# Own queries, other orders in the norms and the first attention, and a first rotary round turned in two halves, in an eight-core two-layer kernel

## Chip, cores and metric

One Trainium2 chip, all eight cores, one launch. The cores don't talk to each other. The time is device microseconds of the slowest core; lower is better.

## The reference, cut to what matters

Two layers over x of four sequences, 512 tokens, 256 features, all in f32:

```python
x = x + gated_linear_attention(layernorm(x))   # 8 heads, chunks of 128 tokens
x = x + golden_experts(layernorm(x))           # 8 experts, F 256, dense, weighted
x = x + rotary_attention(layernorm(x))         # rms_norm inside, 16 heads of 16, causal; returns o @ wo + bo + residual
x = x + top_experts(layernorm(x))              # 16 experts, F 176, top 4 in 2 of 4 groups, and a shared part
# rotary_attention: q = rope(xn @ wq + bq), k = rope(xn @ wk + bk), v = xn @ wv + bv
# out = softmax(causal(q k^T / 4)) @ v
```

## The kernel before, in words

Two cores share a sequence. Both compute the first layer over all 512 tokens (four tiles of 128); from the rotary attention's scores on, each has two tiles of its own (OWN: tiles 0 and 3, or 1 and 2). Keys and values are needed of all tiles, queries of the core's own. Nearly every product is three matmuls (mm3, lines 71 to 73): high part by high, high by low, low by high, of operands that were split in two. Each engine has its own instruction list; semaphores join them. PE is TensorE, DVE VectorE, ACT ScalarE, POOL GpSimd, SP the queue that issues all loads.

**First attention** (linear_attention). TensorE's order is written out: scores(0), the values of tiles 0 and 1, ends_turned (the decayed keys transposed), the values of tiles 2 and 3 (v_psum), scores(1), scores(2), the states' products (kv), scores(3), outputs, variances, projections (from L574 back to the values). scores(n) for n over 1 waits until masked(n - 2) has copied the earlier scores out (L413). ScalarE copies the transposed keys (L299) and the values (L301), loads its table, rounds weight chunks 2 to 7 of the ring (L158), and then squares the outputs (L307) for variances(0) (L550); from it lv (L311), rs, y and its rounding follow, between ScalarE and VectorE, up to the projections. VectorE does masked(0) to masked(2), copies of the states and their sums, and masked(3).

**Experts** (experts). x0 has four tiles, so by_half is true; x1 has two and it is false. The norm: moments (bn_stats, L697), roots (three small steps), normalised (xhat), per half; ScalarE gives the first value of the root; TensorE transposes xhat (L825) and runs keep_clock products (dummies into an unread bank, L80) in its waits. Then routing (folded is L839), and chunk by chunk up (twelve 512-wide matmuls) and down (twelve 256-wide ones, t over four tiles). up(c) waits for the chunk's low part, stream.s["low"], from GpSimd (L164); its high part is ScalarE's (L158). The sum of all chunks is added to x by added (L790), in two parts, once the last down has raised stream.s["used"].

GpSimd's list in x0: low parts of chunks 0 to 7, then split_rotary_weights (load_rotary: high and low part of w, a copy of sel, wo's two parts), then the low parts of chunks 8 to 15.

**Rotary attention** (rotary_attention). Norm as above with two roots, TensorE's transpositions of xr (L1371) between rows of keep_clock. project makes keys (banks 2, 3) and queries (banks 4, 5) of all 512 tokens, the queries' first half ahead of the keys' second; then the values. VectorE's angled (L1249) adds the bias and multiplies with the tables; the query tables are zero outside the own tiles, so qa + qb (L1261) and a sum over two tiles per slot (L1263) pick the own queries. ScalarE and VectorE split the result. Then four rounds of four heads: keys_stacked and queries_stacked spread heads over partitions (L1409, L1410), ScalarE and VectorE copy them (q_stack, L1140 and L1272), scores (L1433) give each head's rows, VectorE takes their maxima (L1282) in the order SCORES and splits them in two (maxima_split, L1293, L1295), TensorE turns them (maxima_turned, L1444), ScalarE turns rows of heads 0 and 1 and VectorE of heads 2 and 3 into q_stack (L1146, L1300), keys (L1457) in the order KEYS, exps, weighted (L1471), sums and inverses. In the first round VectorE also adds the value bias (L1330) to the values, and ScalarE's query copy waits for VectorE's.

## Time and profile before

| what | us |
|---|---|
| median of three runs | 253.49 (252.67 to 253.5) |
| the profiled execution's own time | 252.16 |
| span of its slowest core, core 1 | 250.0 |
| spans of the eight cores | 247.7 to 250.0 |
| PE busy in the span | 230.7 (92%) |
| DVE, ACT, POOL busy | 160.8, 126.5, 117.6 |
| shares of the chain that ended last | PE 71%, DVE 16%, ACT 5%, DMA 2% |

A row of a timeline gives start, duration, engine, line of the kernel, operation, out<-in, shapes and count; behind it, in brackets, the idle time of that engine before it and what ended it. "busy" of PE includes the dummy products. Times start with the span. The clock is a share of TensorE's full 2.4 GHz.

### The profile page before, as it was taken

What the parts mean: (1) busy time and instruction counts of PE and PEld (TensorE: products, weight loads), DVE (VectorE), ACT (ScalarE), POOL (GpSimd) and SP (SyncE); (2) the same over time, 40 slices, a digit from 0 to 9 for tenths busy, and PEclk for the clock granted to TensorE, in tenths of its full rate; (3) what the DMA queues carried; (4) which work ended last, traced back from release to release, by engine and by line L of the source; (5) the groups of instructions that cost most, each with busy time, mean ns of one, the idle gap of its engine ahead of it and who ended that gap; (6) DMA issues with size and microseconds to landing.
All of it is one profiled execution on the core that took longest, in us unless ns stands there. A gap on an engine that the chain in (4) does not pass through costs nothing.

```text
span 250.0 us, 4614 instructions; the slowest of 8 cores (247.7 to 250.0 us)
## 1 busy us (share of the span) xinstructions
PE 230.7 (92%) x1650; PEld 185.0 (74%) x1650; DVE 160.8 (64%) x439; ACT 126.5 (51%) x251; POOL 117.6 (47%) x137
## 2 busy tenths in 40 slices
PE   7798998699999999999899999998978989999994
PEld 2587865487788888898579445564746989999983
DVE  2779777749673635356778778883385976555572
ACT  2579863243444444425351347757624547666341
POOL 7319860200997353549400358405331259998200
PEclk9799999799999999999999999999999999999998
DMA  5889000880023242427600000000029704660001
GB/s 144 265 275 305 30 3 0 272 243 3 0 63 126 67 126 66 127 63 185 195 0 0 0 3 1 0 4 1 3 67 260 242 1 125 185 191 9 3 0 42
DMA packets 10166, 23.07 MB, mean 92 GB/s; under 512 B 2080, under 2 KB 3616, under 8 KB 10016
## 3 DMA queue, kind: packets, MB, share of 16 engines
q1 hardware_dynamic: 10144, 22.79, 30.6%
q8 instruction: 13, 0.21, 0.3%
q14 instruction: 9, 0.07, 0.1%
HBM read 22.52 MB, written 0.26 MB: 91 GB/s over the span
## 4 chain that ended last, share of the span: by engine, by line
PE 71%; DVE 16%; ACT 5%; issue 3%; DMA 2%; POOL 1%; SPq 1%; DVEq 0%; ACTq 0%
PE psum L71 17%; PE psum L73 16%; PE psum L72 16%; PE psum L80 4%; PE psum L1433 3%; DMA con<-in_con 2%; PE psum L1471 2%; PE psum L1457 2%; DVE psum L1282 2%; PE psum L527 2%; DVE x_h_lo L768 1%; PE psum L1460 1%; DVE psum L778 1%; ACT a_q_stack L1140 1%; DVE x_xhat L715 1%
## 5 line engine op out<-in xcount | busy, mean ns | idle before, releaser
L164 POOL TENSOR_TENSOR ring_lo<-ring_raw,ring_hi 128x128 fp32r<-128x128 f32 (+2 forms) x96 | 83.1, 899 | 61.5 <-ACT ring_hi L158 27.8
L71 PE MATMUL psum<-x_xT_hi,ring_hi 128*128 128x256 f32 (+1 forms) x166 | 54.6, 329 | 0.8 <-POOL ring_lo L164 0.7
L72 PE MATMUL psum<-x_xT_lo,ring_hi 128*128 128x256 f32 (+1 forms) x166 | 53.8, 324 | 0.0
L73 PE MATMUL psum<-x_xT_hi,ring_lo 128*128 128x256 f32 (+1 forms) x166 | 53.8, 324 | 0.0
L744 DVE TENSOR_TENSOR x_gat<-psum,x_sil 128x256 f32<-128x256 f32 (+1 forms) x41 | 21.6, 528 | 36.2 <-PE psum L73 35.2
L664 ACT ACTIVATE x_sil<-psum 128x256 f32<-128x256 f32 (+1 forms) x41 | 19.0, 469 | 37.7 <-PE psum L73 37.7
L158 ACT ACTIVATE ring_hi<-ring_raw 128x768 fp32r<-128x768 f32 x41 | 33.9, 846 | 6.4 <-DMA ring_raw<-in_f 6.4
L71 PEld LDWEIGHTS psum<-x_xT_hi,ring_hi 128*128 128x128 f32 x166 | 31.5, 190 | 3.6 <-POOL ring_lo L164 0.9
L73 PEld LDWEIGHTS psum<-x_xT_hi,ring_lo 128*128 128x128 f32 x166 | 31.5, 190 | 2.8
L71 PE MATMUL psum<-ring_hi,x_h_hi 128*128 128x256 f32 x114 | 32.5, 285 | 0.8 <-DVE x_h_lo L768 0.7
L72 PEld LDWEIGHTS psum<-x_xT_lo,ring_hi 128*128 128x128 f32 x166 | 31.5, 190 | 2.2
L72 PE MATMUL psum<-ring_lo,x_h_hi 128*128 128x256 f32 x114 | 31.9, 280 | 0.0
L73 PE MATMUL psum<-ring_hi,x_h_lo 128*128 128x256 f32 x114 | 31.8, 279 | 0.0
L778 DVE TENSOR_TENSOR psum<-psum,x_gat 128x256 f32<-128x256 f32 (+1 forms) x38 | 20.5, 540 | 4.8 <-PE psum L871 2.9
L685 ACT ACTIVATE x_h_hi<-psum 128x256 fp32r<-128x256 f32 (+1 forms) x38 | 18.0, 474 | 10.2 <-DVE psum L778 10.2
L71 PEld LDWEIGHTS psum<-ring_hi,x_h_hi 128*128 128x128 f32 x114 | 21.4, 188 | 2.2 <-DVE x_h_lo L768 1.4
L72 PEld LDWEIGHTS psum<-ring_lo,x_h_hi 128*128 128x128 f32 x114 | 21.4, 188 | 0.5
L768 DVE TENSOR_TENSOR x_h_lo<-psum,x_h_hi 128x256 fp32r<-128x256 f32 (+1 forms) x38 | 20.1, 529 | 2.4 <-ACT x_h_hi L685 2.0
L73 PEld LDWEIGHTS psum<-ring_hi,x_h_lo 128*128 128x128 f32 x114 | 21.4, 188 | 0.0
L80 PE MATMUL psum<-conb 128*128 128x512 bf16 x80 | 20.2, 379 | 0.8 <-DVE x L790 0.8
L1282 DVE CUSTOM_DVE_ANT_0 psum<-psum,conb 128x512 f32<-128x512 f32 (+1 forms) x32 | 17.3, 579 | 2.3 <-PE psum L1433 2.3
L1152 ACT ACTIVATE a_prob<-psum 128x512 f32<-128x512 f32 x24 | 14.3, 599 | 8.0 <-PE psum L1460 7.8
(308 smaller groups left out, 404.9 us busy)
## 6 DMA issues: line engine op xcount, KB each, us to landing
ring_raw<-in_f SPq DMA_DIRECT2D x41, 384.0 KB, 4.0
l_rope<-in_rope SPq DMA_DIRECT2D x1, 1092.5 KB, 9.8
l_w_raw<-in_w SPq DMA_DIRECT2D x1, 768.0 KB, 4.3
con<-in_con SPq DMA_DIRECT2D x1, 528.5 KB, 8.1
x<-in_x SPq DMA_DIRECT2D x2, 256.0 KB, 3.4
a_w_raw<-in_w SPq DMA_DIRECT2D x1, 512.0 KB, 7.7
l_sel_raw<-in_stack SPq DMA_DIRECT2D x1, 512.0 KB, 5.9
l_wo_raw<-in_wo SPq DMA_DIRECT2D x1, 512.0 KB, 7.4
```

Source lines behind the costliest of these rows:

```text
L71: pe.matmul(out, w_hi, x_hi, start=first, stop=False, skip_group_check=True)
L72: pe.matmul(out, w_hi, x_lo, start=False, stop=False, skip_group_check=True)
L73: return pe.matmul(out, w_lo, x_hi, start=False, stop=last, skip_group_check=True)
L80: pe.matmul(unread, left, right, start=True, stop=True, skip_group_check=True)
L158: act.activation(self.of(c).hi[:, :], self.of(c).raw[:, :], ACT.Copy).then_inc(self.s["high"], 1)
L164: last = pool.tensor_tensor(self.of(c).lo[:, part], self.of(c).raw[:, part], self.of(c).hi[:, part].bitcast(f32), ALU.subtract)
L664: act.activation(sil[c % DEEP][:, :], gate_at(c), ACT.Silu).then_inc(s["silu"], 1)
L685: act.activation(h_hi[c % HB][:, :], h_of(c), ACT.Copy).then_inc(s["h_hi"], 1)
L744: dve.tensor_tensor(gat[c % NG][:, :], up_at(c), sil[c % DEEP][:, :], ALU.mult).then_inc(s["gated"], 1)
L768: dve.tensor_tensor(h_lo[c % HB][:, :], h_of(c), h_hi[c % HB][:, :].bitcast(f32), ALU.subtract).then_inc(s["h_lo"], 1)
L778: dve.tensor_tensor(h_of(c), weights, gat[c % NG][:, :], ALU.mult).then_inc(s["scaled"], 1)
L1282: last = dve.tensor_tensor_reduce(score, score, later, 1.0, -BIG, ALU.add, ALU.max, mx[:, slot, h:h + 1])
```

## The change

Queries: w1 gets two blocks of query columns, one for OWN (0, 3) and one for (1, 2), and in each core's copy the block that isn't its own is zero; TensorE multiplies each block with its two tiles and sums both in 256 columns. The query tables shrink to 256 columns; VectorE's two additions become one. The value bias is added by two one-row matmuls (ones by bias, high and low part, split by GpSimd), ScalarE copies the values out, and TensorE's value tiles go behind the queries, between the stacking, and behind scores 1. The first round's queries are stacked twice, into bank 3 for ScalarE and into bank 7 for VectorE. SCORES and KEYS take heads 0 and 1 first; the first round's maxima are split and turned in two halves of heads. In the experts' norm roots(1) covers all tiles where there are two, and TensorE's waits and dummies are reordered; in the rotary norm there are fewer dummies. The first addition behind an experts stage that has two parts waits for half of the last down product (semaphore half). The first attention has scores 1 and 2 ahead of ends_turned and masked(3) ahead of the states.

```diff
-W1QA, W1KA, W1V, W1N = 0, 256, 512, 768
+W1Q, W1KA, W1V, W1N = (0, 256), 512, 768, 1024
...
-        masked(0)
-        masked(1)
-        masked(2)
+        for n in range(NT):
+            masked(n)
...
-        masked(3)
         gated(0)
...
         scores(0)
         pe.wait_ge(s["wv_lo"], 1)
         values(range(CH))
+        scores(1)
+        scores(2)
         ends_turned()
         values(range(CH, NT)).then_inc(s["v_psum"], 1)
-        scores(1)
-        scores(2)
+        scores(3)
...
-        scores(3)
         outputs(0)
...
         moments(0)
         if by_half:
-            roots(0)
+            roots(0, tiles_of(0))
             add_second(dve, 1)
             moments(1)
+            normalised(0)
+            roots(1, tiles_of(1))
         else:
             add_second(dve, 1)
-            roots(0)
-        normalised(0)
-        if not by_half:
             moments(1)
-        roots(1)
+            roots(1, slice(0, tiles))
+            normalised(0)
         normalised(1)
...
+        if part < parts - 1:
+            dve.wait_ge(s["half"], 1)
+        else:
+            dve.wait_ge(stream.s["used"], first_chunk + chunks)
...
+                if c == chunks - 1 and t == HT - 1:
+                    last.then_inc(s["half"], 1)
...
-        for f in range(2):
-            for step in ("stats", "var_eps", "rstd0"):
-                pe.wait_ge(s[step], f + 1)
-                if f == 0 or not by_half:
-                    keep_clock(pe, bank(5), *spare)
-            if f == 1 and by_half:
-                keep_clock(pe, bank(5), *spare, 1)
-            transposed(f)
+        steps = [(step, f, 2) for f in range(2) for step in ("stats", "var_eps", "rstd0")]
+        for step, f, times in steps[:5]:
+            pe.wait_ge(s[step], f + 1)
+            keep_clock(pe, bank(5), *spare, times)
+        transposed(0)
+        pe.wait_ge(s["rstd0"], 2)
+        keep_clock(pe, bank(5), *spare, 1)
+        transposed(1)
...
-SCORES = tuple((1, (h,)) for h in range(HPT)) + ((0, (0, 1)), (0, (2, 3)))
-
-KEYS = ((0, (0, 1)), (0, (2, 3)), (1, (0, 1)), (1, (2, 3)), (2, (0, 1, 2, 3)), (3, (0, 1, 2, 3)))
+SCORES = ((1, (0,)), (1, (1,)), (0, (0, 1)), (1, (2,)), (1, (3,)), (0, (2, 3)))
+
+KEYS = ((0, (0, 1)), (1, (0, 1)), (0, (2, 3)), (1, (2, 3)), (2, (0, 1, 2, 3)), (3, (0, 1, 2, 3)))
...
+TILE_STEP = tuple(slice(a, b + 1, b - a) for a, b in OWN)
...
         def q_stacked(t):
             act.wait_ge(s["qs_psum"], t + 1)
-            if t == 0:
-                act.wait_ge(s["qs_dve"], 1)
             for hh in range(on_act(t)):
-                last = act.activation(q_stack[t % 3][:, hh, :], q_bank(t)[:, 0:TQ], ACT.Copy, scale=head(hh))
+                last = act.activation(q_stack[t % 3][:, hh, :], (bank(3) if t == 0 else q_bank(t))[:, 0:TQ], ACT.Copy, scale=head(hh))
             last.then_inc(s["qs_act"], 1)
...
+        def values(m):
+            act.wait_ge(s["v_psum"], m + 1)
+            act.activation(vs[:, 2 * m:2 * m + 2, :, 0:DH1], v_bank(m).rearrange("p (i h v) -> p i h v", i=2, h=H1), ACT.Copy).then_inc(s["v_sb"], 1)
+
+        act.wait_ge(ready["pad"], 1)
         k_stacked(0)
         q_stacked(0)
+        values(0)
         k_stacked(1)
+        values(1)
...
-        step(dve.tensor_tensor(qa[:, :], qa[:, :], qb[:, :], ALU.add))
-        by_slot = qa[:, :].rearrange("p (s j t) -> p s j t", s=NS, j=per_slot)
-        dve.tensor_tensor(qrot[:, :].rearrange("p (s t) -> p s t", s=NS), by_slot[:, :, 0, :], by_slot[:, :, 1, :], ALU.add).then_inc(s["q_rot"], 1)
+        dve.tensor_tensor(qrot[:, :], qa[:, :], qb[:, :], ALU.add).then_inc(s["q_rot"], 1)
...
-            for hh in range(on_act(t), HPT):
-                last = dve.tensor_scalar(q_stack[t % 3][:, hh, :], q_bank(t)[:, 0:TQ], head(hh), None, ALU.mult)
-            last.then_inc(s["qs_dve"], 1)
+            heads = HPT - on_act(t)
+            dve.tensor_tensor(q_stack[t % 3][:, on_act(t):, :], q_bank(t)[:, 0:TQ].unsqueeze(1).broadcast_to([P, heads, TQ]),
+                              rope[:, R_HEAD + on_act(t):R_HEAD + HPT].unsqueeze(2).broadcast_to([P, heads, TQ]), ALU.mult).then_inc(s["qs_dve"], 1)
...
-        def maxima_split(t):
-
-            parts = [mparts[:, :, :, k] for k in range(TOPS)]
-            dve.wait_ge(s["max"], NU * (t + 1))
+        def maxima_split(t, heads=slice(0, HPT)):
+
+            parts = [mparts[:, :, heads, k] for k in range(TOPS)]
+            first = heads.stop < HPT
+            dve.wait_ge(s["max"], NU * t + (NU // 2 if first else NU))
             dve.wait_ge(ready["pad"], 1)
-            if t >= 1:
-                dve.wait_ge(s["mT_psum"], t)
-            dve.tensor_scalar(parts[0].bitcast(f32r), mx[:, :, :], -1.0, None, ALU.mult).then_inc(s["parts"], 1)
-            dve.wait_ge(s["parts"], TOPS * t + 1)
-            dve.scalar_tensor_tensor(parts[1], mx[:, :, :], -1.0, parts[0], ALU.mult, ALU.subtract).then_inc(s["parts"], 1)
+            if not first:
+                dve.wait_ge(s["mT_psum"], turns_of(t) - 1)
+            dve.tensor_scalar(parts[0].bitcast(f32r), mx[:, :, heads], -1.0, None, ALU.mult).then_inc(s["parts"], 1)
+            dve.wait_ge(s["parts"], 1 if first else parts_of(t) - 1)
+            dve.scalar_tensor_tensor(parts[1], mx[:, :, heads], -1.0, parts[0], ALU.mult, ALU.subtract).then_inc(s["parts"], 1)
...
-        dve.wait_ge(ready["pad"], 1)
-        for m in range(2):
-            dve.wait_ge(s["v_psum"], m + 1)
-            for i in range(2):
-                last = dve.tensor_tensor(vs[:, 2 * m + i, :, 0:DH1], v_bank(m)[:, i * D:(i + 1) * D].rearrange("p (h v) -> p h v", h=H1),
-                                         rows[:, 0:D].rearrange("p (h v) -> p h v", h=H1), ALU.add)
-        last.then_inc(s["v_sb"], 1)
-        for m in range(NU):
+        for m in range(NU // 2):
             maxima(0, m)
-        maxima_split(0)
+        maxima_split(0, slice(0, HPT // 2))
+        for m in range(NU // 2, NU):
+            maxima(0, m)
+        maxima_split(0, slice(HPT // 2, HPT))
...
-            for step, times in (("stats", 3), ("var_eps", 5), ("rstd0", 4)):
+            for step, times in (("stats", 3), ("var_eps", 4), ("rstd0", 3 - 2 * f)):
...
-        project(bank(4), W1QA, of(0))
...
-        project(bank(4), W1QA, of(1)).then_inc(s["q_psum"], 1)
-        project(bank(5), W1QA + P, slice(0, T)).then_inc(s["q_psum"], 1)
-        for i in range(NT):
+
+        own_hi, own_lo = ([xT[:, k, :].rearrange("p (i t) -> p i t", t=P) for k in range(KC)] for xT in (xT_hi, xT_lo))
+        for m in range(2):
+            for o, tiles in enumerate(TILE_STEP):
+                for k in range(KC):
+                    col = W1Q[o] + m * P
+                    last = mm3(pe, bank(4 + m)[:, 0:TQ], w.hi[:, k, col:col + P], w.lo[:, k, col:col + P], own_hi[k][:, tiles, :], own_lo[k][:, tiles, :],
+                               (o, k) == (0, 0), (o, k) == (len(OWN) - 1, KC - 1))
+            last.then_inc(s["q_psum"], 1)
+
+        def values(i):
+            out, tt = v_bank(i // 2)[:, (i % 2) * D:(i % 2 + 1) * D], slice(i * P, (i + 1) * P)
+            pe.matmul(out, ones[:, :], bv_hi[:, :], start=True, stop=False, skip_group_check=True)
+            pe.matmul(out, ones[:, :], bv_lo[:, :], start=False, stop=False, skip_group_check=True)
             for k in range(KC):
-                tt = slice(i * P, (i + 1) * P)
-                last = mm3(pe, v_bank(i // 2)[:, (i % 2) * D:(i % 2 + 1) * D], xT_hi[:, k, tt], xT_lo[:, k, tt],
-                           w.hi[:, k, W1V:W1V + D], w.lo[:, k, W1V:W1V + D], k == 0, k == KC - 1)
+                last = mm3(pe, out, xT_hi[:, k, tt], xT_lo[:, k, tt], w.hi[:, k, W1V:W1V + D], w.lo[:, k, W1V:W1V + D], False, k == KC - 1)
...
+            if t == 0:
+                stacked(t, 0, qrot_hi, qrot_lo, TQ, bank(3))
...
-        def maxima_turned(t):
-            pe.wait_ge(s["parts"], TOPS * (t + 1))
+        def maxima_turned(t, first=False):
+            pe.wait_ge(s["parts"], TOPS if first else parts_of(t))
             if t >= 2:
                 pe.wait_ge(s["recip"], t - 1)
             elif t == 0:
-                pe.wait_ge(s["qs_act"], 1)
+                pe.wait_ge(*((s["qs_dve"], 1) if first else (s["mT"], HPT // 2)))
...
-            if u < 2:
+            if u in (0, 2):
                 pe.wait_ge(s["mT" if u == 0 else "mT_dve"], HPT // 2 * (t + 1))
             if t == 0 and u == 2:
-                pe.wait_ge(s["v_sb"], 1)
+                pe.wait_ge(s["v_sb"], 2)
...
+        pe.wait_ge(ready["bv"], 1)
+        values(0)
+        values(1)
         pe.wait_ge(ready["sel"], 1)
         pe.wait_ge(s["rot_lo"], 1)
-        keep_clock(pe, bank(3), *spare, 4)
+        keys_stacked(0)
+        keep_clock(pe, bank(2), *spare, 1)
         pe.wait_ge(s["rot_lo"], 2)
-        keys_stacked(0)
         queries_stacked(0)
-        keep_clock(pe, bank(3), *spare, 3)
-        pe.wait_ge(s["ks"], 1)
-        keep_clock(pe, bank(3), *spare, 3)
-        pe.wait_ge(s["qs_dve"], 1)
-        keep_clock(pe, bank(3), *spare, 2)
+        values(2)
         for m in range(NU):
             scores(0, m)
-            if m >= 1:
+            if m == 1:
+                values(3)
+                keys_stacked(1)
+            elif m >= 2:
                 keep_clock(pe, bank(4), *spare, 2)
-            if m == 1:
-                keys_stacked(1)
             if m == 3:
                 queries_stacked(1)
+            if m == 4:
+                maxima_turned(0, True)
         scores(1, 0)
         scores(1, 1)
-        keep_clock(pe, bank(4), *spare, 3)
-        maxima_turned(0)
-        keep_clock(pe, bank(4), *spare, 4)
         for t in range(NST):
             more = t < LAST
             keys(t, 0)
+            if t == 0:
+                maxima_turned(0)
...
-            if t >= 2:
-                inverses_spread(t - 2)
             if t + 2 < NST:
                 keys_stacked(t + 2)
             keys(t, 2)
+            if t >= 2:
+                inverses_spread(t - 2)
...
+        pool.wait_ge(s["small"], 48)
+        pool.tensor_copy(ones[:, :], con[0:1, C_TRI:C_TRI + P])
+        pool.tensor_copy(bv_hi[:, :], rows[0:1, 0:D]).then_inc(s["bv_hi"], 1)
+        pool.wait_ge(s["bv_hi"], 1)
+        pool.tensor_tensor(bv_lo[:, :], rows[0:1, 0:D], bv_hi[:, :].bitcast(f32), ALU.subtract).then_inc(s["bv"], 1)
...
-    host["w1"] = by_rows(np.concatenate([even(q), odd(q), even(k), odd(k), a["L1_attn_wv"]], 1))
+    queries = np.concatenate([even(q), odd(q)], 1)
+    w1 = [by_rows(np.concatenate([queries if own == tiles else np.zeros_like(queries) for own in OWN] + [even(k), odd(k), a["L1_attn_wv"]], 1))
+          for tiles in OWN]
```

## Rows read from the trace of the kernel before

**Rows 1.** Cores: span, granted clock.

```profile
core 1: 250.0 us, clock 0.983
...
core 4: 248.6 us, clock 0.992
```

**Rows 2.** Windows, core 1, 52 to 118 us, TensorE: share, instructions, clock.

```profile
52.00:118.00 66.00, 65.89 (x377) 1.00 0.31 90
```

**Rows 3.** Timeline, ScalarE, 24 to 35 us: start, duration, engine, line, what.

```profile
25.62 1.02 ACT L301 ACTIVATE a_v_sb<-psum 128x1024 f32<-128x1024 f32 x1 [0.82 <-PE psum L73]
...
27.96 4.52 ACT L158 ACTIVATE ring_hi<-ring_raw 128x768 fp32r<-128x768 f32 x6
32.38 0.58 ACT L307 ACTIVATE a_sq<-psum 128x512 f32<-128x512 f32 x1
34.26 0.69 ACT L311 ACTIVATE a_lv<-psum,con 128x512 f32<-128x512 f32 x1 [1.30 <-PE psum L550]
```

**Rows 4.** Timeline, TensorE, 25 to 35 us.

```profile
25.51 2.06 PE L527 MATMUL psum<-a_qd,a_kn 64*128 64x128 f32 x32
...
33.09 1.13 PE L550 MATMUL psum<-a_sq,con 128*128 128x256 f32 x4
```

**Rows 5.** Timeline, GpSimd, first attention and first expert stage.

```profile
11.23 0.29 POOL L115 CAST a_wr_hi<-a_wr_raw 128x128 fp32r<-128x128 f32 x1 [0.43 <-DMA a_cols<-in_cols]
...
65.68 1.47 POOL L115 CAST l_w_hi<-l_w_raw 128x1536 fp32r<-128x1536 f32 x1
67.23 3.52 POOL L117 TENSOR_TENSOR l_w_lo<-l_w_raw,l_w_hi 128x1536 fp32r<-128x1536 f32 x1
...
76.02 1.86 POOL L164 TENSOR_TENSOR ring_lo<-ring_raw,ring_hi 128x768 fp32r<-128x768 f32 x1
```

**Rows 6.** Timeline, TensorE, first matmul that needs weight chunk 8.

```profile
78.36 0.39 PE L71 MATMUL psum<-x_xT_hi,ring_hi 128*128 128x512 f32 x1
```

**Rows 7.** Timeline, TensorE, norm of the first experts, core 1.

```profile
45.76 0.66 PE L825 MATMUL psum<-con,x_xhat 128*128 128x128 f32 x4 [1.86 <-DVE x_xhat L715]
...
51.57 1.05 PE L839 MATMUL psum<-con,x_lgT 16*128 16x8 f32 x8
```

**Rows 8.** The same stretch on core 4.

```profile
45.95 0.66 PE L825 MATMUL psum<-con,x_xhat 128*128 128x128 f32 x4 [1.85 <-DVE x_xhat L715]
...
50.58 1.05 PE L839 MATMUL psum<-con,x_lgT 16*128 16x8 f32 x8
```

**Rows 9.** Windows, core 1, TensorE, 47 to 51 us: busy, count, clock.

```profile
47.00:51.00 4.00, 4.00 (x21) 0.57 1.09 340
```

**Rows 10.** Timeline, TensorE, last down product and second norm.

```profile
118.81 0.28 PE L72 MATMUL psum<-ring_lo,x_h_hi 128*128 128x256 f32 x1
...
119.98 0.27 PE L73 MATMUL psum<-ring_hi,x_h_lo 128*128 128x256 f32 x1
...
127.96 0.60 PE L1371 MATMUL psum<-con,a_xr 128*128 128x128 f32 x4
```

**Rows 11.** Timeline, VectorE, rotary attention up to its second round.

```profile
120.36 0.69 DVE L790 TENSOR_TENSOR x<-x,psum 128x512 f32<-128x512 f32 x1 [1.83 <-PE psum L73]
...
131.85 0.75 DVE L1249 SCALAR_TENSOR_TENSOR a_ka<-psum,l_cols,l_rope 128x512 f32<-128x512 f32 x1 [0.86 <-PE psum L73]
...
136.12 0.69 DVE L1261 TENSOR_TENSOR a_qa<-a_qa,a_qb 128x512 f32<-128x512 f32 x1
...
139.25 0.88 DVE L1272 TENSOR_SCALAR a_q_stack<-psum,l_rope 128x256 fp32r<-128x256 f32 x2 [1.06 <-PE psum L1410]
140.04 1.41 DVE L1330 TENSOR_TENSOR l_vs<-psum,l_rows 128x256 f32<-128x256 f32 x4
...
148.65 0.70 DVE L1282 CUSTOM_DVE_ANT_0 psum<-psum,conb 128x512 f32<-128x512 f32 x1
```

**Rows 12.** Timelines, VectorE and TensorE, norm of the second experts.

```profile
186.00 0.42 DVE L697 BATCH_NORM_STATS2 x_st<-xo 128x6 f32<-128x256 f32 x1
...
188.39 0.44 PE L825 MATMUL psum<-con,x_xhat 128*128 128x128 f32 x2 [0.42 <-DVE x_xhat L715]
```

More of the change, by code:

```diff
@@ L1030, in sb @@
         return ctx.enter_context(nc.sbuf_tensor(f"a1_{name}", shape, dt))
-    w, wo, sel, rope, cols, rows, vs, mparts, ready = weights
+    w, wo, sel, rope, cols, rows, (ones, bv_hi, bv_lo), vs, mparts, ready = weights
     st, mv = sb("st", [P, NT, 6]), sb("mv", [P, NT, 2])
@@ L1575, in rotary_attention, with load_rotary @@
     return {"gpsimd": gpsimd, "scalar": scalar, "vector": vector, "tensor": tensor, "added": added}
[L1578 to L1580 removed]
+def load_rotary(nc, outer, between, temporary, kept, con, dram):
+    s = sems(nc, kept, "l1", "small w_in w_hi w wo_in wo_hi wo sel_in sel pad bv_hi bv")
     w, wo = Pair(nc, outer, "l1_w", [P, KC, W1N]), Pair(nc, outer, "l1_wo", [P, NST, D])
@@ L1607, in pads @@
         pool.memset(vs[:, :, :, DH1:DH1 + 1], 1.0).then_inc(s["pad"], 1)
-    return (w, wo, sel, rope, cols, rows, vs, mparts, s), sync, gpsimd, pads
+    return (w, wo, sel, rope, cols, rows, (ones, bv_hi, bv_lo), vs, mparts, s), sync, gpsimd, pads
 def build(nc, dram, out):
@@ L1860 @@
     for core in range(NCORES):
-        own = dict(host, **of_core[core % shares])
+        own = dict(host, **of_core[core % shares], w1=w1[core % shares])
         own["x"] = a["L0_attn_x"][core // shares]
```

45 lines of the change are left out of this document (22 added, 23 removed).

## The prediction

> **What bounds the kernel now.** The profiled execution took 252.16 us, its slowest core's span is 250.0 us; the median of the runs shown is 253.49, 1.33 above it. I make the sum against 252.16 and carry the difference to 253.49. The list of cores comes first: core 1 is the slowest, and core 4, which starts as late, ends 1.4 us earlier at a higher mean clock [rows 1]. The stage windows come next: from 52 to 118 us TensorE is busy all the time, so in the first experts only its own time, or a wait put into it, counts [rows 2]. Around that stage stand three serial stretches: the end of the first attention, the norms, and the start of the rotary attention. There I read the timelines of one engine each and asked what released each step. A difference under 0.5% (1.27 us) can't be told from none.
>
> **First attention: score products ahead of the value projection.** Before, ScalarE copies the values at 25.62, loads a table, rounds six weight chunks and only then squares the first outputs at 32.38; it has no gap there, and the square ends at 32.96 [rows 3]. TensorE starts the variances at 33.09, so the two arrive nearly together [rows 4]. Score products 1 and 2, one block of 2.06 [rows 4], stood behind the values; now they stand before their second half. The values are complete 2.06 plus about 0.1 later (scores 2 also wait for the first masked copy), about 27.9, and ScalarE's whole queue moves with them: the square starts at 34.6. The slack was about 0.1. **+2.2.** What the move wins (masked copy 3 leaves VectorE's path to the gating) lies under that wait and costs and gives nothing; y, its roundings and both projections hang on ScalarE. Bounds: 0 (were the six roundings not in line) and 2.3.
>
> **Norm before the first experts.** VectorE's order is the same for four tiles. Before, TensorE waited 1.86 for the first xhat, and afterwards its clock fell: from 47 to 51 us its mean is 0.57, which is 3.4 us at 1.2 GHz and 0.6 at 2.4 [rows 7, 9]. Core 4 had the same wait (1.85) and kept 2.4 GHz; from the first transposition to the folding it took 4.63 where core 1 took 5.81 [rows 7, 8]. Four dummy products now stand in that wait, and leave some 0.7 of it. The first transposition now stands behind the wait for both halves' statistics, but xhat 0 comes after these anyway: nothing. **−1.15** (5.81 − 4.63) on the slowest core; bounds 0 and −1.7.
>
> **Weights of the rotary attention.** The load keeps its bytes (1024 in place of 768 KB of weights, 836 in place of 1092 of tables). GpSimd's split grows from 1536 to 2048 elements a row: the copy at 1.47/1536 and the subtraction at 3.52/1536 us an element give 0.49 + 1.17 [rows 5]. New behind it, and ahead of weight chunk 8, are a copy of ones (128 wide) and the split of the value bias (256 wide), on one partition. The nearest rows have 128 partitions: 0.29 for a 128-wide copy [rows 5], from which 0.4 for 256, and 256 × 2.29 ns = 0.6 to 0.7 for the subtraction: 1.35. They could be nearly free on one partition (0.3 in all); I take the full price, since the rows vary with the width alone.
> By the Trainium skill (GPSIMD Engine Reference, Elementwise — side-by-side cycle accounting) the eight cores each serve their own partitions and a two-input operation pays some 2.6 cycles an element of the row, whatever the number of rows; by that, too, the sum would have 1.35 and not 0.3.
> So GpSimd finishes 3.0 later. Chunk 8 was ready at 77.88 and TensorE takes it at 78.36 [rows 5, 6]: 0.48 of cover, and **+2.5** of TensorE's own time (1.5 if the small copies are free). Chunk 9 is needed 4.2 later (twelve 512-wide matmuls and twelve 256-wide ones), more than the 1.86 that its own lower part takes [rows 5], and is ready in time again. In a stage without gaps nothing gives it back.
> Core 1's clock fell after a wait of 1.86 [rows 7, 9]; this wait is longer, and every core has it. The earlier dip was 3.4 us long [rows 9]; where TensorE has no gap, 3.4 us at half speed lose 1.7. **+1.7**, since the slowest core sets the time and one that falls is enough; bounds 0 and 1.7.
> By the Trainium skill (TensorE: Matmul & The Clock Gate, What's actually happening) the low setting is the default and only activity lifts it. By it the stall would cost more than its length; without it, the sum would be rival 1's.
>
> **End of the first experts to the second round of the rotary attention.** The first addition waits for half of the last down product: six of twelve matmuls, (119.98 − 118.81)/10 = 0.117 each, **−0.7** [rows 10], and its VectorE row starts at 119.66 in place of 120.36 [rows 11]. The second transposition (127.96, [rows 10]) stood behind dummy products, not behind its data (ready about 127.3): five of them fewer give another 0.6, so −1.3. Six query matmuls leave the place before the keys' second half (0.7, of which about 0.15 is a new wait for the lower part): the first rotary product, 131.85 [rows 11], comes 1.85 earlier. The matmul columns of the queries stay (24 of 256 for 12 of 256 and 6 of 512): the zero weights buy nothing there. VectorE saves: two products 512 to 256 wide (0.3 each), and 0.69 plus 0.43 of additions become 0.43 [rows 11]; less what waits for TensorE, 1.0. Stacking: ScalarE no longer waits for VectorE's 0.88, which becomes one 512-wide operation of about 0.69, and the keys are stacked before the queries are ready: 0.75. First scores: −3.6. In the first round value tile 3 (8 × 0.117) and the next keys (0.57) stand between scores 2 and 3, where VectorE, with fewer heads behind it, has only 1.3 of maxima to do: it waits about 0.7. The 1.41 of value additions [rows 11] lay mostly beside ScalarE's stacking; the two copies that replace them lie on ScalarE beside the maxima. The two-half turn puts ScalarE's rows early, but VectorE's rows go behind scores 1,1 and keys 0. The second round's first maximum, 148.65 [rows 11], comes **−2.8** earlier. Later rounds keep their 7.8: their maxima (the same six, reordered), the turn and 24 weighted products follow one another as before; stacking in one operation (0.2) ends before TensorE's next scores. So −2.8 in all, the 0.7 among it; bounds −1.3 and −4.5.
>
> **Norm before the second experts.** The roots of slot 0 no longer stand between its statistics and those of slot 1 (186.00 [rows 12]), which come 1.0 earlier; xhat 0 then stands before xhat 1 (0.33), and the last transposition (188.39 [rows 12]) waits for the first and a dummy: **−0.45**; bounds 0 and −0.7.
>
> Sum: 2.2 − 1.15 + 2.5 + 1.7 − 2.8 − 0.45 = **+2.0**: 254.2 against 252.16, 255.5 against the median.
>
> **Rivals.**
> Rival 1, the clock holds through the stall. For it: core 4 kept it through 1.85. Against: one core that falls is enough. 2.0 − 1.7 = +0.3: 253.8, no change.
> Rival 2, faster: the lead of the keys carries. Keys of round 0 start some 4.5 earlier, since they need only ScalarE's rows. If a round's length is set by TensorE and the exponentials, not by the maxima, the rounds inherit 4.5, not 2.8: it decides where the second round's first maximum stands over 3.5 us earlier. With the clock held, 0.3 − 1.7 = −1.4: 252.1. For it: TensorE has little idle time there. Against: the first maximum of each round follows VectorE's turn.
> Rival 3, the first attention's gaps on TensorE (about 0.8 and 1.1, new) drop the clock as well, over variances and projection: the 1.2 between cores 1 and 4 [rows 7, 8] once more: +3.2, 256.7. Against: each gap is about half the 1.86 after which core 1 fell, or a little more.
> Rival 4, the change doesn't do what it says: own queries and halves save work that nothing waits for, and only the first 1.3 of the rotary gain comes: +3.5, 257.0. Against: VectorE is the last to finish before each step there.
>
> **How the numbers follow.** Forecast 0.38; rival 1 0.22; rival 2 0.2; rival 3 0.1; rival 4 0.1. The forecast's own range is 254.3 to 256.4 (small copies free, a shorter dip). All cases: 251.9 to 256.8. Slower by over 0.5% (above 254.76): most of the forecast and of rivals 3 and 4, 0.5; faster (under 252.22): half of rival 2 and the edge of rival 1 with both stalls short, 0.2; within, 0.3.
>
> **What would show it.** ScalarE's square L307 at about 34.6 and its six roundings right before it; TensorE idle for 2 to 2.8 us before chunk 8, released by GpSimd's lower part, and a granted clock of 0.5 behind it; no dip behind the first experts' norm on any core; the second round's first maximum 26.2 us after the first addition of the stage's start (148.65 − 120.36 = 28.3 before, less 2.1: the 2.8 without its first 0.7). The forecast is wrong if chunk 8 is ready in time, if the square doesn't move, or if rotary attention gains over 4 us.

## The result and the profile after

The changed kernel takes 256.95 us (median of four runs, 255.15 to 258.08) against 253.5 of before (four runs, 252.67 to 253.5): 3.5 us slower by the medians, and 3.7 (2.6 to 4.8) by the ratio, 1.0147 with a 95% interval of 1.0102 to 1.0191. The forecast was 255.5 with a range of 254.3 to 256.4, and up to 256.8 with the rivals: the sign is right, the size is not, and the time is just above both ranges. The profiled execution took 256.78, that of before 252.16. The experiments ran on three other occasions (1 to 4, 5 to 8, 9 to 12), each beside the kernel before, and executions in which cores of a die were held at a lower clock whatever the kernel are left out of their times and ratios, which for 1 to 4 leaves no ratio and one execution of before, 251.8.

The list of cores comes first again. Core 4 is the slowest now, and its mean clock is the lowest:

```profile
core 1: 252.5 us, clock 0.985
...
core 4: 255.0 us, clock 0.971
...
core 7: 252.1 us, clock 0.993
```

About 1.0 of core 4's span comes from a stretch that the change doesn't touch. Near its start its clock is at 1.2 GHz for 6.8 us; cores 1, 2 and 5 have 3.4 us of that, as four cores had before, and cores 0, 3, 6 and 7 none, and ScalarE's square starts at 35.8 on core 4, at 34.4 to 35.1 and at 33.6 to 34.2 on the others. Core 4 and then core 1, from 8 to 15 us:

```profile
8.00:15.00 7.00, 6.03 (x27) 5.92 (x28) 4.39 (x15) 3.32 (x6) 3.25 (x4) 0.51 0.79 238
8.00:15.00 7.00, 5.85 (x31) 5.47 (x32) 4.82 (x15) 3.32 (x6) 3.25 (x4) 0.76 0.81 242
```

**Rows 3 answered (ScalarE, core 1).** The square starts at 35.03 where it was 32.38 [rows 3], still right behind the values and the six roundings. On cores 3, 6 and 7, which have no lower clock ahead of it in either trace, it moves by 2.18 to 2.25.

```profile
28.28 1.02 ACT L301 ACTIVATE a_v_sb<-psum 128x1024 f32<-128x1024 f32 x1 [0.81 <-PE psum L73]
...
30.61 4.51 ACT L158 ACTIVATE ring_hi<-ring_raw 128x768 fp32r<-128x768 f32 x6
35.03 0.57 ACT L307 ACTIVATE a_sq<-psum 128x512 f32<-128x512 f32 x1
```

**Rows 7 to 9 answered (TensorE, norm of the first experts, core 1).** No wait ahead of the first transposition, a clock of 1.00, and 4.64 us to the folding where it was 5.81 [rows 7]. None of the eight cores has a lower clock there; before, cores 0, 1 and 5 had one.

```profile
48.31 0.66 PE L827 MATMUL psum<-con,x_xhat 128*128 128x128 f32 x4
...
52.95 1.05 PE L841 MATMUL psum<-con,x_lgT 16*128 16x8 f32 x8
```

```profile
47.00:51.00 4.00, 3.15 (x18) 1.62 (x19) 3.14 (x13) 1.60 (x4) 1.43 (x1) 1.00 0.48 170
```

**Rows 5 and 6 answered (GpSimd, then TensorE, core 1).** The split of the weights takes 6.52 where it took 4.99 [rows 5]; the three new operations have one partition and take 0.28, 0.39 and 0.72, 1.39 in all, the price of 128 partitions. TensorE waits 2.24 for chunk 8; on all cores it is 2.23 to 2.28. The stall costs a little more than this gap, which starts only at the modelled end of the last product: from the folding (52.95) to the first addition of the rotary stage (123.55) core 1 takes 70.6, and in experiment 2, where chunk 8 is in time, every core takes 68.1. So it costs 2.5.

```profile
67.07 1.90 POOL L115 CAST l_w_hi<-l_w_raw 128x2048 fp32r<-128x2048 f32 x1
69.05 4.62 POOL L117 TENSOR_TENSOR l_w_lo<-l_w_raw,l_w_hi 128x2048 fp32r<-128x2048 f32 x1
...
78.91 0.28 POOL L1622 CAST l_ones<-con 1x128 fp32r<-1x128 f32 x1
79.14 0.39 POOL L1623 CAST l_bv_hi<-l_rows 1x256 fp32r<-1x256 f32 x1
79.62 0.72 POOL L1625 TENSOR_TENSOR l_bv_lo<-l_rows,l_bv_hi 1x256 fp32r<-1x256 f32 x1
```

```profile
82.14 0.50 PE L71 MATMUL psum<-x_xT_hi,ring_hi 128*128 128x512 f32 x1 [2.24 <-POOL ring_lo L164]
```

Behind it the clock fell on four cores of eight (2, 3, 4 and 6). Windows, core 4 (TensorE, its weight loads, the other engines, then the clock):

```profile
83.00:87.00 4.00, 4.00 (x11) 3.14 (x12) 0.00 (x0) 1.32 (x3) 1.68 (x1) 0.57 0.04 13
```

From chunk 8's first product to the first addition of the rotary stage those four take 42.94 to 42.96, the other four 41.39 to 41.41: the fall costs 1.55.

**Rows 11 answered (VectorE, core 1).** This is where the forecast parts from the trace.

```profile
123.55 0.69 DVE L790 TENSOR_TENSOR x<-x,psum 128x512 f32<-128x512 f32 x1 [1.13 <-PE psum L73]
...
134.31 0.75 DVE L1260 SCALAR_TENSOR_TENSOR a_ka<-psum,l_cols,l_rope 128x512 f32<-128x512 f32 x1 [0.43 <-PE psum L73]
...
141.72 0.69 DVE L1281 TENSOR_TENSOR a_q_stack<-psum,l_rope 128x512 fp32r<-128x512 f32 x1 [2.00 <-PE psum L1424]
143.29 0.70 DVE L1291 CUSTOM_DVE_ANT_0 psum<-psum,conb 128x512 f32<-128x512 f32 x1 [0.88 <-PE psum L1449]
...
151.05 0.70 DVE L1291 CUSTOM_DVE_ANT_0 psum<-psum,conb 128x512 f32<-128x512 f32 x1
...
159.79 0.70 DVE L1291 CUSTOM_DVE_ANT_0 psum<-psum,conb 128x512 f32<-128x512 f32 x1 [0.46 <-PE psum L1449]
```

The half product saves its 0.7 (the wait ahead of the addition is 1.13, it was 1.83). Counted from the addition, the second round starts 27.5 later (151.05 − 123.55); it was 28.29 [rows 11], and 26.2 was forecast. VectorE's first rotary product comes 10.76 after the addition where it came 11.49: with the half product 1.4 earlier, and 1.85 was forecast. VectorE now waits 2.00 for the stacked queries. In TensorE's timeline value tiles 0 and 1 stand right ahead of the stacking, each opened by two products with a single row:

```profile
137.76 0.38 PE L1412 MATMUL psum<-l_bv_hi,l_ones 1*128 1x256 f32 x1
137.98 0.28 PE L1413 MATMUL psum<-l_bv_lo,l_ones 1*128 1x256 f32 x1
138.18 0.39 PE L71 MATMUL psum<-l_w_hi,a_xT_hi 128*128 128x256 f32 x1
138.41 0.28 PE L72 MATMUL psum<-l_w_lo,a_xT_hi 128*128 128x256 f32 x1
...
139.10 0.38 PE L1412 MATMUL psum<-l_bv_hi,l_ones 1*128 1x256 f32 x1
139.32 0.27 PE L1413 MATMUL psum<-l_bv_lo,l_ones 1*128 1x256 f32 x1
...
140.34 0.39 PE L1423 MATMUL psum<-a_krot_hi,l_sel 128*128 128x512 f32 x1
```

Tile 0 takes 1.34 and tile 1 takes 1.24, where eight steps of 0.117 are 0.94. Each of the first three products, the two with one row and the one behind them, is followed only after 0.20 to 0.23.

The next round then takes 8.74 (159.79 − 151.05), which is not in the forecast at all: before, it took 7.8. TensorE waits for VectorE behind the second turn, in a place that seven dummy products covered before, and then runs at half clock (timeline, then windows, core 1):

```profile
149.72 0.38 PE L1460 MATMUL psum<-con,l_mparts 128*128 128x128 f32 x2
151.91 0.51 PE L1449 MATMUL psum<-a_k_stack,a_q_stack 128*128 128x256 f32 x2 [1.81 <-DVE a_mx L1291]
...
153.45 0.63 PE L1424 MATMUL psum<-a_krot_lo,l_sel 128*128 128x512 f32 x1
153.88 0.63 PE L1473 MATMUL psum<-a_q_stack,a_k_stack 128*128 128x512 f32 x1
```

```profile
153.00:156.00 3.00, 3.00 (x10) 1.93 (x8) 1.81 (x7) 1.57 (x3) 2.65 (x3) 0.50 0.03 5
```

A product of 512 columns starts every 0.43 in place of 0.23. By the starts of their maxima, cores 0, 1, 3, 4, 5 and 7 need 8.4 to 9.2 for this round, cores 2 and 6, which keep their clock there, need 7.7. Cores 3 and 4 have both falls; core 4 is the slowest.

### The profile page after: what moved, and what is told of

The parts are those of the page before. It is cut to its first block, busy times and chain, and to the rows that moved or that the text cites. A ratio compares the mean times of both kernels' runs of the same rounds, so it can differ in the third digit from the quotient of the medians.

```text
span 255.0 us, 4601 instructions; the slowest of 8 cores (251.3 to 255.0 us)
## 1 busy us (share of the span) xinstructions
PE 231.4 (91%) x1645; PEld 187.1 (73%) x1645; DVE 158.5 (62%) x430; ACT 126.6 (50%) x253; POOL 120.2 (47%) x140
## 4 chain that ended last, share of the span: by engine, by line
PE 57%; DVE 20%; POOL 8%; ACT 7%; issue 4%; DMA 3%; SPq 1%; DVEq 0%; ACTq 0%
PE psum L71 14%; PE psum L72 13%; PE psum L73 12%; POOL ring_lo L164 3%; PE psum L1449 3%; DMA con<-in_con 3%; PE psum L1487 2%; ACT ring_hi L158 2%; PE psum L1473 2%; POOL l_w_lo L117 2%; PE psum L80 2%; DVE psum L1291 2%; PE psum L525 1%; DVE x_gat L741 1%; DVE x_h_lo L765 1%
## 5 line engine op out<-in xcount | busy, mean ns | idle before, releaser
L71 PE MATMUL psum<-ring_hi,x_h_hi 128*128 128x256 f32 x114 | 32.5, 285 | 0.8 <-DVE x_h_lo L765 0.7
L80 PE MATMUL psum<-conb 128*128 128x512 bf16 (+1 forms) x57 | 14.9, 379 | 0.8 <-DVE x_st L695 0.7
```

What stands on the lines that cost most here:

```text
L71: pe.matmul(out, w_hi, x_hi, start=first, stop=False, skip_group_check=True)
L80: pe.matmul(unread, left, right, start=True, stop=True, skip_group_check=True)
```

## The experiments

Each local number below is read in the trace of the experiment; "addition" is the first addition of the rotary stage, "round 0" and "round 1" run from one round's first maximum to the next one's.

### 1. The first attention's old order

```diff
-        scores(1)
-        scores(2)
         ends_turned()
         values(range(CH, NT)).then_inc(s["v_psum"], 1)
-        scores(3)
+        scores(1)
+        scores(2)
...
         last.then_inc(s["kv_psum"], 1)
+        scores(3)
```

VectorE's masked(3) goes back behind the states as well.

> The changed kernel with the first attention's order of before (scores 1 and 2 behind the whole value projection, scores 3 and masked copy 3 later). Theory A (values late, ScalarE's queue with them): the square starts 2.2 us earlier, at 31.8 in place of 34.0 on core 7, everything behind it moves with it, the time falls by 2.2 from 256.95 to about 254.7. Rival B (the later stages have slack that the 2.2 only fill): the square moves, the end of the first experts does not, and the time stays within 0.5 of 256.9.

The square starts at 30.6 to 32.5 over the cores (33.6 to 35.8 in the changed kernel), and what follows moves with it: from the square to the first addition core 2, which has no fall behind chunk 8, takes 88.6, and such cores of the changed kernel 88.5 to 88.6. That is theory A, and rival B is out. The time is 253.54 beside 251.8 of before: 1.7 over it, where the change was 3.5 over. So it moved by 1.8 and not the whole 2.2, with more falls of the clock than in the changed kernel's profile (behind chunk 8 on seven cores, in round 1 on all eight). The 251.8 is a single execution; in the later experiments the kernel before took 251 to 253 in most of its executions, so differences between times in experiments 1, 2 and 4 are good to about 1 us, and the traces decide there.

### 2. Chunks 8 and 9 ahead of the later splits

In effect (the two calls are handed to the function that splits the rotary weights):

```diff
         pool.tensor_copy(sel[:, :], sel_raw[:, :]).then_inc(s["sel"], 1)
+        stream.low(pool, RING)
         pool.wait_ge(s["wo_in"], 16)
         wo.split(pool, s["wo_hi"], 1, s["wo"])
+        stream.low(pool, RING + 1)
         pool.wait_ge(s["small"], 48)
```

> The changed kernel with GpSimd's lower parts of weight chunks 8 and 9 ahead of the splits of the output weights and of the value bias. Same work in another order. Theory A: TensorE's idle 2.23 us before chunk 8 is gone, and with it the clock's fall behind it on those cores that had one: 2.2 less on every core and up to 3.9 less on the slowest, 253.0 to 254.7. Rival B (the fall of the clock comes anyway, or slack later takes it): 2.2 less at most, 254.7 or above; the granted clock between 80 and 88 us would still show 0.6 on some core.

No core waits there, and none has a lower clock behind it. On core 4, from the folding to the first addition of the rotary stage:

```profile
51.81 1.05 PE L841 MATMUL psum<-con,x_lgT 16*128 16x8 f32 x8
...
119.92 0.69 DVE L790 TENSOR_TENSOR x<-x,psum 128x512 f32<-128x512 f32 x1 [1.14 <-PE psum L73]
```

That is 68.1 as on every core, 2.5 less than in the changed kernel without the fall. The execution with the least time took 252.64 beside 251.8: 0.8 over before in place of 3.5, so 2.6 less, within theory A's 2.2 to 3.9. Four cores still have the fall in round 1.

### 3. The wait kept, the clock kept

```diff
             slot = stream.of(first_chunk + c)
+            if name == "gate_psum" and tiles == NT and c == RING:
+                pe.wait_ge(s["silu"], c - DEEP + 1)
+                keep_clock(pe, gate_at(c), *spare, 8)
             pe.wait_ge(stream.s["low"], first_chunk + c + 1)
```

> The changed kernel with eight dummy products (0.25 us each) ahead of the wait for chunk 8's lower part: the wait is as long, but TensorE is busy in it. Theory A: no core shows a lower clock between 80 and 88 us; the slowest core, which had one, is 1.7 us less: 255.2. Rival B (the fall costs the slowest core nothing, since TensorE then waits less later): 256.9. The difference to the kernel without the stall is the pure wait, 2.2.

TensorE, core 6: the dummies leave 0.52 of the wait.

```profile
79.54 1.67 PE L80 MATMUL psum<-conb 128*128 128x512 bf16 x7
81.72 0.50 PE L71 MATMUL psum<-x_xT_hi,ring_hi 128*128 128x512 f32 x1 [0.52 <-POOL ring_lo L164]
```

From 81 to 85 the clock is 1.00 on all eight cores, and all take 41.4 from chunk 8 to the addition; in the changed kernel half took 42.95. So the fall is caused by the idle wait and costs 1.55. No execution of this kernel gives a comparable time, so the expected 255.2 was neither found nor refuted. Over all its executions the cores with a mean clock of 0.97 or more have a median span of 251.85; the changed kernel's cores, half of which fell behind chunk 8 in its profile, have 252.7.

### 4. Dummies behind the second turn

```diff
             if t == 0:
                 maxima_turned(0)
+                keep_clock(pe, bank(5), *spare, 7)
```

> The changed kernel with seven dummy products behind the second turn of the first round's maxima, where TensorE waits 1.8 us for VectorE and its clock then falls to 1.2 GHz for some 3 us. Theory A (round 1 takes 9.2 us in place of 7.8 because of the clock): no core has a lower clock there, round 1 takes 7.8 to 7.9, the time is 1.4 less, 255.5. Rival B (round 1 is longer because of the new order of its scores and keys on TensorE): round 1 keeps its 9.2 and the time stays at 256.9.

```profile
150.53 1.67 PE L80 MATMUL psum<-conb 128*128 128x512 bf16 x7
152.50 0.50 PE L1449 MATMUL psum<-a_k_stack,a_q_stack 128*128 128x256 f32 x2 [0.30 <-DVE a_mx L1291]
```

Round 1 takes 7.69 or 7.70 on every core: theory A, and rival B falls, since the order of scores and keys is that of the change. Round 0 keeps its 7.76, so the dummies cost nothing there. The time followed only in part: two executions, 254.49 and 255.24, are 3.1 over 251.8, 0.4 less than the change. Five cores fell behind chunk 8 this time, and the slowest core is one of those.

### 5. The value tiles later

```diff
-        values(0)
-        values(1)
         pe.wait_ge(ready["sel"], 1)
         pe.wait_ge(s["rot_lo"], 1)
         keys_stacked(0)
-        keep_clock(pe, bank(2), *spare, 1)
+        values(0)
         pe.wait_ge(s["rot_lo"], 2)
         queries_stacked(0)
-        values(2)
+        values(1)
...
             if m == 1:
-                values(3)
+                values(2)
                 keys_stacked(1)
+            elif m == 2:
+                values(3)
-            elif m >= 2:
+            elif m >= 3:
                 keep_clock(pe, bank(4), *spare, 2)
```

> The changed kernel with the first keys stacked right after the projections, value tile 1 behind the first queries and tiles 2 and 3 one place later each. Theory A (TensorE itself was late: tiles 0 and 1, 2.6 us, stood ahead of the stacking): the first maximum comes 18.6 to 18.9 us after the first addition of the stage, in place of 19.7, and round 0 stays within 0.4 of its 7.76. Rival B (VectorE's and ScalarE's chain sets the first scores): 19.7 stays.

The first maximum comes 18.6 after the addition, as theory A has it: TensorE and not VectorE was late. But round 0 takes 8.6 in place of 7.76, so 0.85 of the 1.1 is given back, and that part of the expectation is wrong: the second round starts 27.2 after the addition in place of 27.5. Ratio 1.0107 [1.0070, 1.0145]. Most of the tiles' work is on the path wherever it is put before the second round.

### 6. Before, without its seven dummies

```diff
-        keep_clock(pe, bank(4), *spare, 3)
         maxima_turned(0)
-        keep_clock(pe, bank(4), *spare, 4)
```

> The kernel before without the seven dummy products around the turn of the first round's maxima: TensorE then idles about 0.7 us ahead of the turn and 1.0 and some 0.3 behind it. Theory A (it is the length of the single wait that counts, 1.8 us in the changed kernel): most cores keep the clock, round 1 stays at 7.8, the spans of undisturbed cores stay at 247.5 to 250. Rival B (the missing dummies alone drop it): round 1 takes 8.4 to 9.2 on most cores and their spans are 1.0 to 1.4 longer.

TensorE waits 0.86 and 0.33 around the keys there. Two cores of eight fell, and their round 1 takes 9.2 and 9.3; the other six keep 7.9. Ratio 1.0016 [0.9989, 1.0042]. Round 0 is 6.5 in place of 7.0: the dummies cost 0.5 on the path and keep 1.4 away. Neither theory holds whole. Short waits seem able to drop the clock too, but less often; this rests on two cores, 6 and 7, which were also the only ones with a clock of 0.81 near 21 us (3.3 us long), so that something of their own played a part isn't excluded.

### 7. The two norms and the half product alone, on the kernel before

The parts of the change's diff at `roots`, `normalised`, `steps` and `half`, nothing else; in extracts:

```diff
+        if part < parts - 1:
+            dve.wait_ge(s["half"], 1)
+        else:
+            dve.wait_ge(stream.s["used"], first_chunk + chunks)
...
+        steps = [(step, f, 2) for f in range(2) for step in ("stats", "var_eps", "rstd0")]
+        for step, f, times in steps[:5]:
+            pe.wait_ge(s[step], f + 1)
+            keep_clock(pe, bank(5), *spare, times)
+        transposed(0)
```

> The kernel before with three parts of the change alone: both norms' new order and dummies, and the half of the last down product. Theory A, by the forecast's own terms: no core has a lower clock behind the first experts' norm, the slowest core is 1.15 + 0.7 + 0.45 = 2.3 faster (251.2 against 253.5), a core without the fall 1.15 faster (247.7 to 246.6). Rival B (the norm's clock fall only moves elsewhere): the fast cores gain 1.15, the slowest no more than that, 252.3.

251.03 us, ratio 0.9930 [0.9908, 0.9953]: 1.8 less where theory A had 2.3 and rival B 1.2. Both lie at an edge of the interval (251.2 is 0.9909 and 252.3 is 0.9953 of 253.5), so the time alone doesn't decide. The trace does, for theory A: no core has a lower clock behind the norm, and none in the experts behind it. From the square to the first addition of the rotary stage all cores take 86.1, where before took 86.8, or 87.8 to 88.0 with the fall. From round 3's first maximum to the folding of the second experts it takes 25.85, 26.38 before: −0.53 for the second norm. What the time lacks stands later: from 197 us on the two slowest cores, 0 and 1, run at a clock of 0.81 for 15 us, and from the second folding to the end they take 60.0 to 60.2 where cores 2 and 3, without that, take 58.8.

### 8. Four repairs together (1, 2, 4 and 5)

> The changed kernel with four repairs: the first attention's old order, the lower parts of chunks 8 and 9 ahead of the output weights' split, seven dummies behind the second turn, and the value tiles later. Theory A (the terms add): a core without a lower clock takes 247.7 - 0.7 (half) - 1.3 (rotary attention and norm) - 0.9 (values later) = 244.8, the slowest one about 246, so 247.5 to 249 us in all, 0.977 to 0.983 of before. Rival B (each repair only uncovers the next wait): over 252.

249.4, ratio 0.9872 [0.9843, 0.9900]; a core whose clock never fell spans 244.9 (core 3). The 244.8 for such a core was met; the whole time is 0.4 above theory A's 247.5 to 249, and the ratio is above its 0.977 to 0.983, so the expectation was too good there. Rival B, over 252, is out. The two slowest cores, 0 and 1, again have 15 us at a clock of 0.81 behind the second norm, worth about 1.1.

### 9. The value bias by products of 128 rows

```diff
-    ones, bv_hi, bv_lo = (... sbuf_tensor(f"l1_{k}", [1, m], f32r) ...)
+    ones, bv_hi, bv_lo = (... sbuf_tensor(f"l1_{k}", [P, m], f32r) ...)
...
-        pool.tensor_copy(ones[:, :], con[0:1, C_TRI:C_TRI + P])
-        pool.tensor_copy(bv_hi[:, :], rows[0:1, 0:D]).then_inc(s["bv_hi"], 1)
+        pool.tensor_copy(ones[:, :], con[:, C_ID:C_ID + P])
+        pool.tensor_copy(bv_hi[:, :], rows[:, 0:D]).then_inc(s["bv_hi"], 1)
...
```

The subtraction for bv_lo takes all 128 rows as well.

> The changed kernel with the value bias added by products of 128 rows (an identity for the one row of ones, the bias on all partitions) in place of 1 row; the same number of products. Theory A (a product with one row costs more around it than its columns: value tile 0 takes 1.34 us where six products took 0.70 before and eight at 0.117 would be 0.94): each tile takes 0.94 to 1.0, the first maximum comes 19.0 after the first addition in place of 19.7, and GpSimd's three small operations keep their 0.28, 0.39 and 0.71. Rival B (the gap is that of any change of operand tiles): a tile keeps 1.3, and 19.7 stays.

TensorE and GpSimd, core 1:

```profile
136.29 0.28 PE L1412 MATMUL psum<-l_bv_hi,l_ones 128*128 128x256 f32 x1
136.41 0.28 PE L1413 MATMUL psum<-l_bv_lo,l_ones 128*128 128x256 f32 x1
...
137.24 0.28 PE L1412 MATMUL psum<-l_bv_hi,l_ones 128*128 128x256 f32 x1
```

```profile
77.51 0.29 POOL L1622 CAST l_ones<-con 128x128 fp32r<-128x128 f32 x1
77.75 0.40 POOL L1623 CAST l_bv_hi<-l_rows 128x256 fp32r<-128x256 f32 x1
78.23 0.72 POOL L1625 TENSOR_TENSOR l_bv_lo<-l_rows,l_bv_hi 128x256 fp32r<-128x256 f32 x1
```

A tile takes 0.95, the first maximum comes 18.8 after the addition and round 0 takes 7.4: the second round starts 26.2 after the addition, the forecast's own number. GpSimd takes the same for 128 partitions as for one. Ratio 1.0071 [1.0042, 1.0099], about half of the change's loss. In this profile only two cores fell in round 1, where the changed kernel had six, so part of that may be the clock.

### 10. One turn of the first round's maxima

```diff
-        for m in range(NU // 2):
-            maxima(0, m)
-        maxima_split(0, slice(0, HPT // 2))
-        for m in range(NU // 2, NU):
+        for m in range(NU):
             maxima(0, m)
-        maxima_split(0, slice(HPT // 2, HPT))
+        maxima_split(0)
...
         scores(1, 0)
         scores(1, 1)
+        keep_clock(pe, bank(4), *spare, 3)
+        maxima_turned(0)
+        keep_clock(pe, bank(4), *spare, 4)
```

TensorE's two half turns go, and the counts that the engines wait for follow.

> The changed kernel with one turn of the first round's maxima, as before, and before's seven dummy products around it; the order of heads and of the value tiles is that of the change. Theory A (the early half only brings one exponential forward, since TensorE then waits for VectorE's second half): round 0 takes 7.6 to 7.9 as with two halves (7.76), round 1 takes 7.7 to 7.9 on all cores, and the time is that of the changed kernel less the clock's fall, 255.5. Rival B (the halves are worth something): round 0 takes over 8.2.

Round 0 takes 7.80 in place of 7.76, round 1 takes 7.70 on all cores, ratio 1.0099 [1.0065, 1.0133] (254.5): theory A. Turning the first round in halves is worth 0.04, also beside experiment 4, which has dummies too (7.76 and 7.70). One turn without its dummies, which cost the kernel before 0.5 in round 0 (experiment 6), was not run on the changed kernel.

### 11. The repairs with 9, and one unit of keys ahead

Experiments 8 and 9 together, and in round 0:

```diff
                 maxima_turned(0)
-                keep_clock(pe, bank(5), *spare, 7)
+                keys(0, 1)
+                pe.wait_ge(s["v_sb"], 2)
+                keep_clock(pe, bank(6), *spare, 5)
...
-            keys(t, 1)
+            if t > 0:
+                keys(t, 1)
```

> The kernel with the four repairs, with value bias products of 128 rows, and in round 0 the keys of unit 1 ahead of the score products that wait for VectorE. Theory A (TensorE's own work lies on the path up to the second round): 0.35 for each value tile on the path is saved, the second round's first maximum comes 26.0 to 26.6 us after the first addition in place of 27.2, and the time is 248.5 to 249 where the four repairs gave 249.4. Rival B (VectorE and ScalarE set round 0): 27.2 stays, and 249.4.

The second round starts 26.2 to 26.4 after the addition, as theory A has it; 247.7, ratio 0.9827 [0.9800, 0.9854], faster than expected.

### 12. The repairs with 9, the value tiles in the change's places

Experiments 1, 2, 4 and 9 together.

> The kernel with the first attention's old order, chunks 8 and 9 in time and the dummies, and value bias products of 128 rows, but with the change's own places of the value tiles. Theory A (what the tiles cost ahead of the first scores they cost again in round 0 when moved): the second round's first maximum comes within 0.3 of that of the run with the tiles moved, and the time is within 0.4 of it. Rival B (the moved tiles win): 0.8 or more behind it.

The second round starts 26.2 after the addition, as in 11; 247.55, ratio 0.9825 [0.9798, 0.9853]. Theory A: with products of 128 rows the moved tiles and the keys of 11 together win nothing. What the moved tiles do alone was not run; with one-row products it was 0.3 (experiment 5). This is the simplest and, with 11, the fastest version, 1.7% under the kernel before. Its cores:

```profile
core 2: 244.8 us, clock 1.000
...
core 4: 245.1 us, clock 0.992
...
core 6: 243.9 us, clock 1.000
```

## Why the forecast was right in direction and too small

**First attention, +2.2: right.** Measured 2.2 at the square, on the cores without a lower clock ahead of it, and experiment 1 gives it back: 1.8 of it is seen in the time.

**Norm of the first experts, −1.15: right.** 4.64 in place of 5.81 on core 1, no fall on any core; experiment 7 gains 1.8 with the other two small terms, and its trace has all three at their size.

**Chunk 8, +2.5: right.** The idle gap alone is 2.24, but the time between the folding and the addition grows by 2.5 (70.6 to 68.1 in experiment 2). GpSimd's operations cost what the rows of other widths said, and one partition was no cheaper than 128: their three times differ by 0.01 at most in experiment 9. By the Trainium skill (GPSIMD Engine Reference, Elementwise — side-by-side cycle accounting) such an operation with two inputs costs some 2.6 cycles for each element on each of the eight cores. The trace fits that: 4.62 for 2048 elements a row and 0.72 for 256, and in experiment 9 the same 0.72 on 1 and on 128 partitions.

**The clock behind the stall, +1.7: right where it fell, 1.55.** It fell on four cores of eight, the slowest among them, and experiment 3 shows that the idle wait is the cause. Rival 1 is out, though for each single core it was about an even chance.

**Rotary attention, −2.8: the step that failed, in two ways.** First, a mis-sized term: "value tile 3 (8 × 0.117)", and with it the three tiles ahead of it, for which the sum has no term. The two products with one row cost 0.3 more a tile than that (experiment 9: 0.9 for three tiles and 0.4 for one), and three of the four tiles lie ahead of the first scores, the fourth in round 0. Measured −0.7 − 0.8 = −1.5; with products of 128 rows (experiment 9) −0.7 − 2.1 = −2.8. Experiment 9 shows that it is the one row that costs; by what means stays open. That the sum of the whole step then fits is in part luck, since smaller errors cancel: VectorE's first rotary product was forecast 1.85 earlier and comes 1.4 earlier, the first scores 3.6 and in experiment 9 3.2, and round 0 then gives back 0.4 and not 0.8. Second, a wait that I did not see: "later rounds keep their 7.8". I followed VectorE's path only and did not ask what TensorE does while VectorE turns the second half. It waits 1.81 with nothing to do, where seven dummies stood before, and the clock falls: 0.5 to 1.4 on six cores of eight, 1.05 on core 4. The same argument stands in my own working for the wait at chunk 8; here it was not made. Experiment 4 fills that wait and the fall is gone on all cores. Without the fall round 1 is 7.70 and round 2 7.88, each 0.1 shorter than before; the 0.5 to 1.4 are counted against before's round 1, with that 0.1 in them.

**Norm of the second experts, −0.45: right,** −0.53 in experiment 7. Over the same stretch the changed kernel gains only 0.33 on core 7 (26.05 for 26.38), so some 0.2 is lost between; I did not test by what. The inverses' new place is a candidate, no more.

The sum again with measured terms, for a core with both falls like core 4: 2.25 − 1.15 + 2.5 + 1.55 − 1.5 + 1.05 − 0.1 (round 2) − 0.35 = +4.25. Beside it stand 3.5 between the medians, 3.7 by the ratio with an interval of 2.6 to 4.8, and 4.6 between the two profiled executions, where core 4 brings some 1.0 of its own from the beginning. So the 2.2 that the forecast of +2.0 lacks are in the main the 1.3 of the tiles and the 1.05 of round 1. Rival 4 named almost the right size (257.0) and the right rotary gain, 1.3 for 1.5, with the wrong reason: the saved work was waited for, as experiment 9 shows, but one-row products ate 1.3 of it; and its total knows nothing of the fall in round 1. Rival 2 is out: the second round comes 1.5 earlier, 2.8 in experiment 9, where it needed over 3.5. Rival 3 (256.7) is out: no core has a lower clock over the variances and the projection.

What stays open is the time of single repairs: the clock falls on other cores in each execution, so the slowest core's time moved by 0.4 in experiment 4 and 1.2 in experiment 10 for the same repaired round, and by 1.9 in experiment 9 for 1.3 in the trace.

## What to carry to other kernels

When a change takes dummy products out or moves a wait, go along TensorE's own queue and list each place where it will now stand idle: a wait of 1.8 us cost nothing by itself here, but up to 1.4 us by the clock behind it, and seven dummy products that fitted into it cost nothing (experiment 4; those around the turn of before, which did not fit, cost 0.5). Price an operation that the trace lacks by the nearest row only if its shape is near as well; a product with one row was not a product with 128. A reordering that makes the start of a chain earlier is worth what the chain's next meeting point gains: here that was 0.04 for the halves of the turn, and 0.3 of 1.1 for the value tiles put later.

## What was not expected of the hardware

A pair of one-row products (1×128 weights, 256 columns) ahead of six 128-row ones: the second starts 0.22 behind the first, the next two products follow at 0.20 and 0.23, and a tile takes 1.24 to 1.34; with 128 rows each step is 0.12, and a tile takes 0.95.

The same wait does not drop the clock always. Over the profiled executions in which TensorE waits 1.81 us behind the second turn (the changed kernel and experiments 1, 2, 3, 5 and 9; six kernels, 48 cores) it fell on 34; with dummies there (experiments 4, 8, 10, 11, 12) on none of 40. Behind the 2.2 us wait for chunk 8 it fell on 25 of 48 cores. By the Trainium skill (TensorE: Matmul & The Clock Gate, What's actually happening) the gate's window runs freely and does not start with the kernel, so equal work can meet it at different places. The counts fit that, but no run here shows the window itself.
